# Base products of raw rows made ahead, and the mixer's output taken through a precomputed matrix

## What was changed

The layernorm ahead of the experts is linear in the row but for its scale, so the product with the base, low-rank and gate weights (1024 + 136 columns) is made from the raw row, with the mean taken out, and from the mixer's output apart: `r0` is the centered raw row times the weights, `mixed_w` the centered Wout times the weights. The text rows' `r0` is made in the filter stage (48 products, TEXT_PRODUCTS by block), `mixed_w` and the token rows' `r0` in the layers and at the start of the expert stage (72 products, FILL by unit: ahead of the mix, and behind it). Two thirds of these products have 512 columns, one third 136. In the expert stage a tile is left with two products by `mixed_w`, two by Wout, two by the low-rank B, and one of 136 columns; `result_part` and `finish` apply the row's scale on VectorE. All products are plain fp32, and the splits of weights and rows, and the filler products that `keep_clock` made, are gone. The expert weights are loaded once, in the first stage. The text rows' mean is summed on ScalarE ahead of the filters and taken out in the transposing products.

```diff
+PIECES = [slice(0, HALF), slice(HALF, VOC), slice(VOC, VOC + AG)]
+TEXT_PRODUCTS = [0, 2, 2, 3, 2, 3, 2, 3, 2, 3, 2, 3, 2, 3, 10, 6]
+JOB_TILES = {1: 0, 2: 2}
+N_JOB = len(PIECES) * (1 + len(JOB_TILES))
+LAST_JOB = [6, None, 9, None]
+FILL = [(0, 0, 0), (0, 0, 0), (0, 0, 5), (5, 8, 12), (12, 15, 20), (20, 25, 29), (29, 32, 36), (36, 40, 44), (44, 51, 52, 60, 64, 72)]
+JOB_STEPS = [3, 5, 5, 6, 7]
...
+            for k, cols in enumerate(PIECES[:HALVES]):
+                sp.dma_start(weights[:, :, cols], base_t[:, :, cols]).then_inc(weights_in[k], 16)
+            sp.dma_start(weights[:, :, PIECES[HALVES]], ag_t).then_inc(weights_in[HALVES], 16)
...
+            def sum_text(b):
+                act.wait_ge(text_in[b], 16)
+                act.activation(size_of_turn[:].rearrange("p h j -> p (h j)"), row[:, 2 * b + 1], ACT.Copy,
+                               accum_out=text_sum[:, b:b + 1]).then_inc(text_summed, 1)
+                act.wait_ge(text_summed, b + 1)
+                act.activation(text_diag[:, b], ident[:], ACT.Copy, scale=text_sum[:, b:b + 1]).then_inc(text_diag_made, 1)
...
+            def move_r0(k):
+                act.wait_ge(r0_done, k + 1)
+                if k < BATCH * HALVES:
+                    h, b = divmod(k, BATCH)
+                    act.activation(r0_text[:, b, PIECES[h]], text_ps[:], ACT.Copy).then_inc(r0_moved, 1)
+                else:
+                    came = text_ps[:, 0:BATCH * AG].rearrange("p (b n) -> p b n", b=BATCH)
+                    act.activation(r0_text[:, :, PIECES[HALVES]], came, ACT.Copy).then_inc(r0_moved, 1)
...
+            act.wait_ge(trig_made, TRIGS)
+            for b in range(BATCH):
+                sum_text(b)
...
             def turn_text(k):
                 b, part = divmod(k, 2)
                 pe.wait_ge(text_in[b], 16)
+                pe.wait_ge(text_diag_made, b + 1)
                 if k >= 2:
                     pe.wait_ge(winc_made, k - 1)
+                pe.matmul(text_bank[k], minus_mean[:], text_diag[:, b].unsqueeze(1).to_broadcast([P, 4, P]), start=True, stop=False)
                 for c in range(4):
-                    mm = pe.transpose(text_bank[k][:, c], row[:, 2 * b + 1, (4 * part + c) * P:(4 * part + c + 1) * P], ident[:])
+                    mm = pe.matmul(text_bank[k][:, c], row[:, 2 * b + 1, (4 * part + c) * P:(4 * part + c + 1) * P], ident[:],
+                                   start=False, stop=c == 3)
                 mm.then_inc(text_turned, 1)
+            def text_product(at):
+                k, c = divmod(at, KC)
+                if k < BATCH * HALVES:
+                    h, b = divmod(k, BATCH)
+                    dst, done = text_ps[:], c == KC - 1
+                else:
+                    h, b = HALVES, k - BATCH * HALVES
+                    dst, done = text_ps[:, b * AG:(b + 1) * AG], c == KC - 1 and b == BATCH - 1
+                if c == 0:
+                    pe.wait_ge(weights_in[h], 16)
+                    if k == 0:
+                        pe.wait_ge(proj_moved, BATCH)
+                    else:
+                        pe.wait_ge(r0_moved, min(k, BATCH * HALVES))
+                mm = pe.matmul(dst, xT[:, b, c], weights[:, c, PIECES[h]], start=c == 0, stop=c == KC - 1)
+                if done:
+                    mm.then_inc(r0_done, 1)
+            def text_products(lo, hi):
+                for at in range(lo, hi):
+                    text_product(at)
...
             for n in range(N_BLOCK):
                 expand(n)
+                text_products(sum(TEXT_PRODUCTS[:n]), sum(TEXT_PRODUCTS[:n + 1]))
...
-            def split_low(n):
...
+            def result_bias(t):
+                pool.tensor_tensor(row[:, t], row[:, t], base_bias[:], ALU.add).then_inc(h2_b_made, 1)
...
-                        split_low((i - 2) * GROUP + k)
...
+            def center_tokens(b):
+                dve.wait_ge(tokens_mean_done, b + 1)
+                dve.tensor_tensor(kT[:, b * KC:(b + 1) * KC], job_ps[b][:, 0:P].unsqueeze(1).to_broadcast([P, KC, P]),
+                                  kT[:, b * KC:(b + 1) * KC], ALU.add).then_inc(tokens_centered, 1)
...
+            def result_part(t):
+                dve.wait_ge(h2_b_made, t + 1)
+                if LAST_JOB[t] is not None:
+                    dve.wait_ge(job_moved, LAST_JOB[t])
+                if t > 0:
+                    dve.wait_ge(result_made, HALVES * t)
                 for h in range(HALVES):
...
+                    dve.scalar_tensor_tensor(part[:, half(h)], r0[t][:, half(h)], r_rstd[:, t:t + 1], row[:, t, half(h)],
+                                             ALU.mult, ALU.add).then_inc(part_made, 1)
+            def finish(t):
+                for h in range(HALVES):
+                    dve.wait_ge(r_done, HALVES * t + h + 1)
+                    dve.wait_ge(part_made, HALVES * (t + 1))
+                    dve.scalar_tensor_tensor(row[:, t, half(h)], r_ps[t % 2][:, half(h)], r_rstd[:, t:t + 1], part[:, half(h)],
+                                             ALU.mult, ALU.add).then_inc(result_made, 1)
...
+            for t in range(TILES):
+                after = min(2, TILES - 1 - t)
+                gate_pick(t)
+                gate_weigh(t)
+                low_rank(t)
+                if after > 0:
+                    residual(t + 1)
+                result_part(t)
+                if after > 1:
+                    mixed_stats(t + 2)
+                finish(t)
+                if after > 1:
+                    mixed_normal(t + 2)
...
+            def move_job(k):
+                act.wait_ge(job_done, k + 1)
+                act.activation(job(k)[2], job_bank(k), ACT.Copy).then_inc(job_moved, 1)
...
+            def gate_ratio(t):
                 act.wait_ge(gate_steps, t * GATE_STEPS + 2)
-                act.activation(ratio[:], gap[:], ACT.Exp).then_inc(ratio_made, 1)
...
+                act.wait_ge(r_rstd_made, t + 1)
+                act.activation(ratio[:], gap[:], ACT.Exp, scale=r_rstd[:, t:t + 1]).then_inc(ratio_made, 1)
...
+            def jobs(lo, hi):
+                for at in range(lo, hi):
+                    k, c = divmod(at, KC)
+                    which, cols, _ = job(k)
+                    if c == 0:
+                        pe.wait_ge(tokens_centered, BATCH)
+                        if k >= 2:
+                            pe.wait_ge(job_moved, k - 1)
+                    rows = wpT[:, c] if which == 0 else kT[:, (which - 1) * KC + c]
+                    mm = pe.matmul(job_bank(k), rows, weights[:, c, cols], start=c == 0, stop=c == KC - 1)
+                    if c == KC - 1:
+                        mm.then_inc(job_done, 1)
...
             def output(t):
+                pe.wait_ge(z_made, t + 1)
+                if t > 0:
+                    pe.wait_ge(h2_made, HALVES * t)
+                for h in range(HALVES):
+                    pe.matmul(y_ps[:, half(h)], z[:, t % 2], wp[:, half(h)], start=True, stop=True).then_inc(y_done, 1)
                 if t == 0:
...
+                    pe.wait_ge(res_made, UNITS)
+                else:
+                    pe.wait_ge(ag_added, t)
+                pe.matmul(ag_ps, z[:, t % 2], mixed_w[:, VOC:VOC + AG], start=True, stop=True).then_inc(ag_done, 1)
+            def base(t):
+                if t >= 2:
+                    pe.wait_ge(result_made, HALVES * (t - 1))
+                if t == 1:
+                    pe.wait_ge(job_moved, N_JOB)
                 for h in range(HALVES):
...
+                    mm = pe.matmul(r_ps[t % 2][:, half(h)], z[:, t % 2], mixed_w[:, half(h)], start=True, stop=False)
+                mm.then_inc(base_done, 1)
+            def turn_low(t):
+                pe.wait_ge(low_made, t + 1)
+                pe.transpose(f_ps[:, 2], low[:], ident[:]).then_inc(low_turned, 1)
+            def low_output(t):
+                pe.wait_ge(lowT_made, t + 1)
                 for h in range(HALVES):
...
+                    pe.matmul(r_ps[t % 2][:, half(h)], lowT[:], wb[:, half(h)], start=False, stop=True).then_inc(r_done, 1)
...
+                    lift_output()
                 if two is not None:
                     hidden(two)
                     back(two)
+                jobs(FILL[i][0], FILL[i][1])
                 center_mix(one)
...
+                if i == 1:
+                    turn_output()
+                    mean_tokens()
+                jobs(FILL[i][1], FILL[i][2])
+            FILLS = FILL[UNITS]
             turn_mixed(0)
-            keep_clock(6)
+            jobs(FILLS[0], FILLS[1])
+            turn_zn(0)
             turn_normal(1, UNITS - 1)
...
+            jobs(FILLS[1], FILLS[2])
+            turn_mixed(1)
+            hidden(UNITS - 1)
+            back(UNITS - 1)
+            turn_zn(1)
             output(0)
...
-            keep_clock(8)
...
-            keep_clock(4)
-            slots(pe, slot)
+            base(0)
+            jobs(FILLS[2], FILLS[3])
+            for t in range(TILES):
```

(139 more changed lines are left out.)

451 lines of the change are left out of this document (157 added, 294 removed).

## The program it belongs to

```python
h = tok_ref(log_dt, x, B, inv_A_real, A_imag, 1024)      # a long filter: 128 rows of 1024 per batch item
h = concatenate([h, txt], axis=1)                        # 256 rows of 1024
h = h + attn_ref(layernorm(h), ...)                      # Win -> 4 layers of width 128 -> layernorm -> Wout + bout
h = h + ffn_ref(layernorm(h), ...)                       # experts

def ffn_ref(x, gate_w, base_w, base_b, lora_A, lora_B):  # 8 experts, rank 16, top 2
    weights, selected = top_k(einsum('bsd,ed->bse', x, gate_w), 2)
    weights = softmax(weights)
    result = einsum('bsd,od->bso', x, base_w) + base_b
    w_full = sum(one_hot(selected, 8) * weights[..., None], axis=2)
    low = einsum('bsd,erd->ebsr', x, lora_A)
    return result + 2.0 * einsum('ebsr,eor,bse->bso', low, lora_B, w_full)
```

## Where the time went without the edit

| | before |
|---|---|
| timed, median of 3 | 256.94 us (253.42 to 263.1) |
| profiled execution, own time | 253.99 us |
| its span on the slowest core | 252.2 us |
| PE busy | 186.7 us (74%), 1040 matmuls |
| DVE busy | 177.2 us (70%) |
| POOL busy | 138.1 us (55%) |
| ACT busy | 109.1 us (43%) |
| granted TensorE clock, mean | 0.838 |

### Its profile

How to read it: one execution, slowest core, us unless ns; L and a number is a source line. 1 busy time by engine, 2 the same in 40 slices (tenths; PEclk the granted TensorE clock), 3 DMA queues, 4 the chain that set the end, 5 groups by cost and what they waited for, 6 DMA issues and landing times.

```text
span 252.2 us, 3348 instructions; the slowest of 8 cores (249.8 to 252.2 us)
## 1 busy us (share of the span) xinstructions
PE 186.7 (74%) x1040; PEld 160.0 (63%) x1040; DVE 177.2 (70%) x358; ACT 109.1 (43%) x271; POOL 138.1 (55%) x226
## 2 busy tenths in 40 slices
PE   0297483837986795566667475757999999999994
PEld 0256482837985694464646364646878888888883
DVE  0999999999964746959495969683677564583602
ACT  3995366666545446636465555524510112101000
POOL 3885696969823797948667574832451405104000
PEclk9999755555559889959587959589999999999999
DMA  4891000000001990031252000000000020200202
GB/s 86 230 304 62 3 3 0 0 0 3 0 0 33 278 313 6 4 116 27 88 131 99 0 3 0 0 1 1 0 3 0 0 86 0 83 4 0 83 0 83
DMA packets 4385, 13.45 MB, mean 53 GB/s; under 512 B 912, under 2 KB 1296, under 8 KB 4112
## 3 DMA queue, kind: packets, MB, share of 16 engines
q1 hardware_dynamic: 4368, 13.24, 17.4%
HBM read 11.14 MB, written 2.10 MB: 52 GB/s over the span
## 4 chain that ended last, share of the span: by engine, by line
PE 30%; POOL 15%; DVE 12%; issue 8%; ACT 2%; POOLq 0%; DVEq 0%; ACTq 0%
PE banks L1494 22%; POOL wf L1015 4%; DVE scan_gain L1260 4%; POOL rotation_products L105 4%; POOL l_rstd L1010 3%; DVE turned_y L1255 2%; PE banks L1526 1%; PE banks L1441 1%; PE banks L1511 1%; POOL rot L108 1%; DVE conv L1264 1%; PE banks L1425 1%; POOL row L1032 1%; POOL rot L107 1%; PE banks L1416 1%
## 5 line engine op out<-in xcount | busy, mean ns | idle before, releaser
L733 PE MATMUL k_ps<-xs,ys 128*64 128x32 f32 x256 | 29.9, 293 | 14.3 <-DVE ys L584 10.8
L733 PEld LDWEIGHTS k_ps<-xs,ys 128*64 128x64 f32 x256 | 28.5, 224 | 15.7 <-DVE ys L584 15.0
L1494 PE MATMUL banks<-wf,x_hi 128*128 128x512 f32 x128 | 36.1, 399 | 0.0
L1494 PEld LDWEIGHTS banks<-wf,x_hi 128*128 128x128 f32 x128 | 23.1, 189 | 4.8
L1010 POOL TENSOR_TENSOR l_rstd<-var,minus_half 128x2 f32<-128x2 f32 x16 | 11.2, 701 | 25.6 <-ACT squares L1304 25.4
L1015 POOL TENSOR_TENSOR wf<-wf_raw,wf 128x472 fp32r<-128x472 f32 x18 | 24.8, 1405 | 0.5 <-POOL rot L108 0.5
L1260 DVE TENSOR_TENSOR_SCAN scan_gain<-rate,state,turned_y 128x256 f32<-128x256 f32 x16 | 22.3, 1435 | 0.0
L1304 ACT ACTIVATE squares<-banks,eps_part 128x128 f32<-128x128 f32 x32 | 11.4, 366 | 22.2 <-PE banks L1431 21.4
L1450 PE MATMUL banks<-y2l,w 128*128 128x256 f32 x64 | 20.9, 483 | 0.0
L1494 PE MATMUL banks<-wf,x_lo 128*128 128x512 f32 x64 | 20.4, 390 | 0.0
L1431 PE MATMUL banks<-center_sc,mix 128*128 128x128 f32 x32 | 6.3, 324 | 18.2 <-DVE mix L1268 18.2
(11 more groups left out here) (229 smaller groups left out, 474.4 us busy)
## 6 DMA issues: line engine op xcount, KB each, us to landing
wf_raw<-in_experts SPq DMA_DIRECT2D x8, 708.0 KB, 5.4
w<-in_w_t SPq DMA_DIRECT2D x2, 1024.0 KB, 11.3
out<-row SPq DMA_DIRECT2D x8, 256.0 KB, 2.0
row<-in_txt SPq DMA_DIRECT2D x2, 512.0 KB, 7.0
kT<-in_row_bias SPq DMA_DIRECT2D x2, 512.0 KB, 10.7
win_sb<-in_win_t SPq DMA_DIRECT2D x1, 512.0 KB, 4.2
par<-in_tok_a SPq DMA_DIRECT2D x2, 128.0 KB, 3.5
c_in_sb<-in_tok_c SPq DMA_DIRECT2D x4, 64.0 KB, 2.7
```

What stands on the lines that cost most here:

```text
L733: mm = pe.matmul(k_ps[g % 2][0:NB, first + h], y[:, r, h].rearrange("p a b -> p (a b)"), x[:, r, h].rearrange("p b a -> p (b a)"), start=T ...
L1494: mm = pe.matmul(dst[:, half(h)], x, w, start=(start and k == 0), stop=(stop and k == 2))
```

## Timing with the edit

The kernel now needs 7.7% more time.

The changed kernel is slower: 274.91 us (median of 4) against 256.06 us of the kernel before (median of 4), a ratio of 1.0772 with a 95% interval of 1.0653 to 1.0891. (In some executions of either kernel the cores of one die ran at a lower clock, 263 us before and 294 us after; the comparisons leave these out.) The profiled execution took 274.83 us, and its span on the slowest core is 273.0 us against 252.2.

The account below looks back on a forecast made before the run. It took TensorE to bound the kernel after the last layer and VectorE to be full in the filter stage. 252 less 24 plus 8 plus a little gave about 236 us of span, some 239 us timed, range 226 to 252.

Parts of the forecast that it names:

- counted as 8 us: Filter stage: a cost of 5 us for the text products and 3 us for the new text sums.
- 5 us for fitting some 31 us of text products: Filter stage: some 31 us of text products fit TensorE's free time only if its clock rises; cost 5 us.
- 3 us had been counted: Filter stage: the new text sums cost 3 us.
- counted as even: Layers: gain from removed splits and delay from added products, part of it hidden, taken to cancel.
- the products behind the mix, at 15 us: Layers: four or five products behind each mix delay the next centering about 2.5 us, about 15 us over six units.
- 7 us were counted for the removal of the splits: Layers: with splits gone from GpSimd and VectorE, VectorE multiply pairs speed up; six units gain 7 us.
- in waits that are there already: Layers: part of the about 15 us delay from products behind the mix hides in existing waits; that part not sized.
- counted as 24 us gained: Expert stage: three tile periods save 22 us, the last drain some 8, moved products give back some 6; 24 net.
- 9.5 was forecast: Expert stage: new tile period of 9.5 us, set by VectorE, with the small waits of the gate.
- 8.7 us of VectorE's work: Expert stage: VectorE's 8.7 us loses about 3 us of split and normalize steps, gains two operations near 0.69 us.
- give back some 6 us: Expert stage: about 16 of the moved wide products stay there and cost some 6 us of the gain.
- The rival in the prediction: Filter stage: at half clock 32 wide products exceed TensorE's free time by about 40 us; near 272 us; slower given 0.10.

## Afterwards

### Why the prediction was wrong

The prediction was 239 us, 226 to 252, and the kernel took 274.91. The main cause is TensorE's time. The change makes 120 new products (80 of 512 columns and 40 of 136) and puts 92 of them into stages in which TensorE was not the bound. In plain fp32 a product of 512 columns takes 0.86 us at full clock; together with the stages' own work that is more time than the stages had, and TensorE became the bound of the first (busy 25.82 of 26 us) and put its products into the path of the second. With three quarters of the 72 token and mixer products left out, the kernel took 247.15 us instead of 274.83: that work alone costs more than the whole loss. In the filter stage, with ScalarE's order changed and the text rows' mean not taken out, so that TensorE waited for nothing over 0.8 us, the 48 text products still put off the layers by 13.3 us against the kernel before.

**The filter stage: counted as 8 us, measured 23.6.** This is the step that failed most: 5 us for fitting some 31 us of text products into TensorE's free time, where 13.3 were measured. "I count 5 us there" was set against the free time over the stage, and the sum per block was not made. A block of filters takes 1.05 us of TensorE at full clock and its two or three products 1.7 or 2.6 us, 3.4 us a block on average in the trace; VectorE needs about 2.6 us (16 blocks, with the tables between them, in 41.3 us of the trace before). Over 14 blocks the difference is some 11 us, and 13.3 were measured with the mean and ScalarE's order out of the way. The remaining 10.3 us are two things. The text mean's sums on ScalarE and the wider transposes put off the first filter product from 29.3 to 38.1 us; 3 us had been counted. And the products share one output bank, whose copy stood behind a chunk's sines in ScalarE's queue: TensorE waited 3.95 us, fell to half clock, and held ScalarE, which held VectorE for 12.1 us. That wait was not in the prediction. VectorE's 12.1 us is the longest wait of the stage but not its price: with the order alone changed it fell to 3.0 us and the layers began only 6.7 us earlier. With only the text rows' mean left in they began 3.0 us earlier. How the 10.3 us divide stays open, for the two overlap.

**The layers: counted as even, measured 12.9 us longer.** Two terms were missing, and one was too small. The preparation of the mixer matrix and of the tokens' mean had no term: on the slowest core the first unit took 12.4 us instead of 7.9 and the second 14.6 instead of 10.7, 8.4 us together. A part of that is clock (0.86 granted in the first unit, 1.00 before); it is not the products, for with three quarters of them left out the two units took 12.4 and 14.6 us all the same. In the six units from the third on, the prediction counted the products behind the mix, at 15 us, and they took 17.4 us of TensorE; another 13.0 us of products stand ahead of the mix and had no term. On the other side, 7 us were counted for the removal of the splits, from the pair of VectorE multiplies alone, and it was worth more: beside the splits and the additions that GpSimd no longer makes there, the scans had taken 1435 ns in the mean and now take 731, 11.2 us over the 16. The six units took 76.9 us together against 73.1 before, and 55.5 with three quarters of the products left out. What was left out there is some 22.7 us of TensorE (an estimate: 24 products at 0.86 us and 9 of 136 columns at 0.23), and 21.4 came back, so next to nothing of it had been hidden "in waits that are there already": TensorE's own order puts the next centering behind the products.

**The expert stage: counted as 24 us gained, measured 16.4.** The direction was right, and two terms were mis-sized. The tile period fell from 16.9 us to 10.5, where 9.5 was forecast (the two tiles timed for the 16.9 were the second and the third, not the third and the fourth; the period is the same). The 9.5 started from 8.7 us of VectorE's work in a window of 14 us; a whole period holds 10.3, the third number behind the length in this line of the trace before:

```profile
203.00:220.00 17.00, 17.00 (x90) 14.31 (x88) 10.33 (x31) 2.38 (x7) 3.98 (x5) 1.00 0.10 35
```

Nor does VectorE set the new period alone: on the chain from 237.68 to 248.40 us it has 4.8 us and TensorE 4.4. One of VectorE's 4.8 us is a small subtraction of the gate, which takes 1.22 us beside GpSimd's addition of a bias to a row and 0.18 us in the first tile, ahead of that addition. The other term is "give back some 6 us": 28 moved products stay in this stage, 16.6 us of TensorE by the chain (3.5, 0.86, 6.87, 3.45 and 1.87 us), and they lie on the path until 237.6 us. The period that holds the last three of these numbers, from the first tile's base products at 218.49 us to the second's at 237.68, took 19.2 us, 8.6 more than the next. With three quarters of the token and mixer products left out the stage took 58.4 us instead of 66.0. Three periods 1 us longer and 8.6 us in place of 6 make some 6 of the 7.6 us that are missing (an estimate); the rest stays open.

**The other side.** The rival in the prediction gave 272 us, by half clock through the filter stage. The time came out there by luck, for the way was another: in the filter stage the clock did rise, to 1.00 from 72 to 98 us, and fell only behind the 3.95 us wait (0.74 from 55 to 72 us). A full engine at full clock was enough.

### What to carry to other kernels

Before work is moved into an engine's idle time, add up that engine's time per step of the stage it goes to, at the price of the new form of the work, and compare it with the step of the engine that sets the pace; a stage's average of free time does not show it. Price also what the moved work needs first (means, transposes, a lift of the weights), and look at which in-order queue empties its banks, since a copy behind an unrelated operation stops the engine that was to be filled. And take the gain of freed engines from every instruction that ran beside them, here the scans as well as the multiplies.

### What the runs showed of the hardware

Taking TensorE's work away did not shorten the filter stage in proportion, and the granted clock fell with the work. With all text products in and ScalarE's order changed, the clock was 1.00 and the filters and products took 52.7 us (38.0 to 90.8 us), 1.6 of them waits. With the same order and an eighth of the products, some 27 us of TensorE less (an estimate: 28 products at 0.86 us and 14 at 0.23), the clock was 0.54 in the mean and they still took 44.6 us, 8.0 of them waits. With a quarter of the products and the old order it was 0.58, and they took 51.5 us, 7.9 of them waits. VectorE's own pace, 41.3 us for the same blocks before the change, is not far below 44.6, so these runs do not tell what the clock alone costs. In the filter stage, then, the clock was at 0.50 for long stretches while TensorE was in part idle and at 1.00 while it was full. The Trainium skill, page "TensorE: Matmul & The Clock Gate", Part 1, says that the throttled state is the default and that activity releases it; these traces agree.

Plain fp32 was dearer than the split products it replaced: 0.86 us for 512 columns against three fp32r products at 0.23 us each (24 in 5.52 us in the chain before the change), 0.69 us. The Trainium skill, page "FP8 and Floating Point Precision", section TensorE Precision Notes, says that true fp32 takes four passes through the array; 0.86 over 0.23 is 3.7, in agreement.

VectorE's scan took 1435 ns in the mean in the kernel before and 731 ns (at most 770) in the changed one. Beside GpSimd's splits of 128x472 a scan took 937 to 1714 ns, and beside GpSimd's addition to a row of 128x1024 the first of a pair took 2851 ns and the second, for the most part behind it, 718. The multiplies ahead of the scans fell from 11.7 to 7.5 us in all. No run takes GpSimd's operations out alone; the cause is read from what overlaps. The Trainium skill, page "SBUF — State Buffer", section Who interferes with whom, says that a VectorE instruction with two SBUF inputs contends with a GpSimd instruction that reads SBUF; the traces agree, and for the scan the mean time was twice as long.
